# Work items of the Mamba stage moved to other steps: B and C sent at step 26, GpSimd's sums four steps behind the softplus, feed-forward products from step 20

**Profile.** The page is one execution under the profiler, slowest core; times in us unless marked ns, Lnnn a source line. Parts: engine busy times, 40 slices in busy tenths (PEclk is TensorE's granted clock), DMA queues, the critical chain, the costliest instruction groups (busy, mean ns, idle before and its releaser), DMA issues. The chain is left out here.

```text
span 2191.7 us, 35824 instructions
## 1 busy us (share of the span) xinstructions
PE 1746.0 (80%) x10792; PEld 1427.9 (65%) x10793; DVE 1683.2 (77%) x2951; ACT 976.4 (45%) x1539; POOL 1241.8 (57%) x759
## 2 busy tenths in 40 slices
PE   5379998994786888879788788877676379898996
PEld 5279898994354545546465565545556279898996
DVE  4757666665499998989989999998944757666665
ACT  1333333331455565656656665665432323332331
POOL 1246555555476666767666676766621246545555
PEclk9999999997888798999989999998587589999998
DMA  6244343343344444344444444444402344333342
GB/s 191 79 110 101 80 83 80 77 79 84 125 139 133 134 137 126 121 142 135 130 127 134 134 130 135 141 133 128 140 28 90 103 109 103 78 76 81 84 77 26
DMA packets 161030, 238.07 MB, mean 109 GB/s; under 512 B 29370, under 2 KB 85296, under 8 KB 160304
## 3 DMA queue, kind: packets, MB, share of 16 engines
q1 hardware_dynamic: 130096, 198.84, 28.7%
q0 software_dynamic: 30720, 36.53, 9.9%
HBM read 202.57 MB, written 38.34 MB: 110 GB/s over the span
## 5 line engine op out<-in xcount | busy, mean ns | idle before, releaser
L1317 POOL TENSOR_TENSOR m_dB<-m_DTU,m_BC 128x1024 f32<-128x1024 f32 x256 | 603.2, 2359 | 274.6 <-DVE PS L1404 233.1
L1404 DVE TENSOR_TENSOR_SCAN PS<-PS,m_ST,m_dB 128x512 f32<-128x512 f32 x512 | 629.4, 1275 | 80.2 <-POOL m_dB L1317 80.2
L1123 ACT ACTIVATE PS<-m_DT,m_A 128x512 f32<-128x512 f32 x512 | 332.6, 682 | 345.0 <-DVE m_ST L1418 344.5
L1114 PEld LDWEIGHTS PS<-keep_ident,m_G 128*128 128x128 f32 x2048 | 257.5, 153 | 183.7 <-DVE m_G L1411 121.2
L1114 PE MATMUL PS<-keep_ident,m_G 128*128 128x128 f32 x2048 | 307.1, 296 | 69.2 <-DVE m_G L1411 68.8
L1411 DVE TENSOR_TENSOR m_G<-PS,m_BC 128x512 f32<-128x512 f32 x512 | 341.6, 677 | 0.0
L605 PE MATMUL PS<-e_xh,e_wh 128*128 128x256 f32 x1008 | 294.1, 292 | 2.4 <-issue 2.1
L605 PE MATMUL PS<-e_xl,e_wh 128*128 128x256 f32 x1008 | 288.6, 286 | 0.0
L605 PE MATMUL PS<-e_xh,e_wl 128*128 128x256 f32 x1008 | 288.2, 286 | 0.0
L662 ACT ACTIVATE e_hh<-e_u 128x512 fp32r<-128x512 f32 x252 | 157.9, 633 | 284.6 <-DVE e_u L718 274.6
L623 PE MATMUL PS<-e_wh,e_hh 128*128 128x256 f32 x1008 | 281.0, 279 | 0.0
(11 more groups left out here) (205 smaller groups left out, 2946.3 us busy)
## 6 DMA issues: line engine op xcount, KB each, us to landing
m_BC<-bc_rows SPq DMA_DIRECT2D x512, 256.0 KB, 3.3
layer_raw<-w SPq DMA_DIRECT2D x64, 512.0 KB
xrows<-r_xn SPq DMA_DIRECT2D x16, 512.0 KB, 4.2
keep_X<-x SPq DMA_DIRECT2D x4, 1024.0 KB, 9.6
sums<-keep_X SPq DMA_DIRECT2D x4, 1024.0 KB, 11.1
out<-keep_X SPq DMA_DIRECT2D x4, 1024.0 KB, 11.0
keep_X<-sums SPq DMA_DIRECT2D x3, 1024.0 KB, 14.4
e_xin<-xrows,e_gix POOLq DMA_INDIRECT x160
```

What stands on the lines that cost most here:

```text
L1114: last = M(PS[:, B_Y + j, ts], G[:, n % NG, j, ts], C["ident"][:, :], is_transpose=True, start=False, stop=(s == DS - 1 and a == CTT - 1))
L1123: return nc.scalar.activation(out, in_, func, **kw)
L1317: G_.tensor_tensor(dB[:, s % 2, :, :], DTU[:, es, :], BC[:, s % NBC, 0:1, :].to_broadcast([P, 2, CT]), ALU.mult).then_inc(dB_ok, 1)
L1404: V.tensor_tensor_scan(state(n, j), state(n, j), dB[:, s % 2, j, :], ST[:, s, e:e + 1], ALU.mult, ALU.add).then_inc(scanned, 1)
```

**Timings so far.**

| what | value |
|---|---|
| time, median of 3 runs | 2192.8 us (2187.25 to 2198.31) |
| the profiled execution's own time | 2193.47 us |
| its span | 2191.7 us |
| busy over the span: PE, DVE, ACT, POOL | 80%, 77%, 45%, 57% |
| mean granted TensorE clock | 0.902 |
| busy from 600 to 1590 us (Mamba): PE, DVE, ACT, POOL | 795.31, 922.05, 602.57, 680.36 us |

**Task.**

```python
def mamba(xn, in_proj_w, conv_w, conv_b, x_proj_w, dt_proj_w, dt_proj_b, A_log, D, out_proj_w):
    xz = jnp.einsum('btd,ed->bte', xn, in_proj_w)
    x_in, z = jnp.split(xz, 2, axis=-1)
    ...
    x_conv = silu(sum(conv_w[:, k] * x_pad[:, k:k + t, :] for k in range(D_CONV)) + conv_b)
    x_dbl = jnp.einsum('bte,fe->btf', x_conv, x_proj_w)
    dt_low, B_ssm, C_ssm = x_dbl[..., :64], x_dbl[..., 64:80], x_dbl[..., 80:]
    dt = jax.nn.softplus(jnp.einsum('btr,er->bte', dt_low, dt_proj_w) + dt_proj_b)
    A = -jnp.exp(A_log)
    def step(h, inp):
        dt_t, B_t, C_t, u_t = inp
        h = h * jnp.exp(dt_t[..., None] * A) + (dt_t * u_t)[..., None] * B_t[:, None, :]
        return (h, jnp.einsum('bes,bs->be', h, C_t))
    ...
    y = (tm(ys) + x_conv * D) * silu(z)
    return jnp.einsum('bte,de->btd', y, out_proj_w)

x = x + mamba(rmsnorm(x), ...)
h = jnp.square(jax.nn.relu(jnp.einsum('btd,ed->bte', rmsnorm(x), c_fc_w)))
x = x + jnp.einsum('bte,de->btd', h, c_proj_w)
```

**Patch.** Only steps in the tables change, and SEND_AT. An entry is (TensorE, ScalarE, VectorE, GpSimd) and `_` is none. `add` and `du` are GpSimd's sum that ends the softplus and its product dt·u; `z` is the gate half of the input projection; `fc`, `q` and `pj` are the feed-forward's first products, squares and last products; `v` and `hr` make the norm ahead of it, `xa` adds to the residual. The two PSUM banks that items use alternate in the order of TensorE's steps, so they follow from the tables.

```diff
         LATE = {
-            ("dt", 2): (0, 1, _, _), ("dt", 3): (3, 4, _, _), ("sp", 1): (_, 6, _, _), ("add", 1): (_, _, _, 8),
-            ("du", 1): (_, _, _, 9), ("sz", 0): (_, 15, _, _), ("g", 0): (18, 19, _, _), ("g", 1): (18, 19, _, _),
+            ("dt", 2): (0, 1, _, _), ("dt", 3): (3, 4, _, _), ("sp", 1): (_, 6, _, _), ("add", 1): (_, _, _, 10),
+            ("du", 1): (_, _, _, 13), ("sz", 0): (_, 15, _, _), ("g", 0): (18, 19, _, _), ("g", 1): (18, 19, _, _),
             ("xn", 0): (_, 30, _, _),
         }
         EARLY = {
...
-            ("z", 1): (20, 21, _, _), ("dt", 0): (21, 22, _, _), ("dt", 1): (22, 23, _, _), ("z", 2): (23, 24, _, _),
-            ("sp", 0): (_, 24, _, _), ("add", 0): (_, _, _, 26), ("du", 0): (_, _, _, 27), ("z", 3): (28, 29, _, _),
+            ("dt", 0): (21, 22, _, _), ("dt", 1): (22, 23, _, _), ("sp", 0): (_, 24, _, _), ("z", 1): (26, 27, _, _),
+            ("add", 0): (_, _, _, 28), ("du", 0): (_, _, _, 30), ("z", 2): (29, 30, _, _), ("z", 3): (30, 31, _, _),
         }
         BACK = {
             ("g", 2): (1, 2, _, _), ("g", 3): (2, 3, _, _),
-            ("out", 0): (4, 5, _, _), ("out", 1): (6, 7, _, _), ("sq", 0): (_, 9, _, _), ("v", 0): (_, _, _, 11),
-            ("hr", 0): (_, 13, _, _), ("xa", 0): (_, _, _, 14), ("hT", 0): (15, 16, _, _), ("hT", 1): (16, 17, _, _), ("xa", 1): (_, _, _, 16),
-            ("fc", 0): (24, 25, _, _), ("fc", 1): (25, 26, _, _), ("q", 0): (_, 26, _, _), ("fc", 2): (26, 27, _, _),
-            ("fc", 3): (27, 28, _, _), ("q", 1): (_, 28, _, _), ("pj", 0): (29, 30, _, _), ("pj", 1): (30, 31, _, _),
+            ("out", 0): (4, 5, _, _), ("out", 1): (6, 7, _, _), ("sq", 0): (_, 8, _, _), ("v", 0): (_, _, _, 14),
+            ("hr", 0): (_, 14, _, _), ("xa", 0): (_, _, _, 16), ("hT", 0): (15, 16, _, _), ("hT", 1): (16, 17, _, _), ("xa", 1): (_, _, _, 18),
+            ("fc", 0): (20, 21, _, _), ("fc", 1): (23, 24, _, _), ("fc", 2): (24, 25, _, _), ("q", 0): (_, 25, _, _),
+            ("fc", 3): (25, 26, _, _), ("q", 1): (_, 26, _, _), ("pj", 0): (27, 28, _, _), ("pj", 1): (28, 29, _, _),
         }
...
-        SEND_AT = 22
+        SEND_AT = 26
```

**Outcome.** Faster: a run takes 3.0% less time than it did.

The changed kernel takes 2126.4 us (median of 4 runs, 2125.02 to 2129.35) against 2191.5 us of the kernel before, measured beside it: a ratio of 0.9702, 95% interval 0.9674 to 0.9729.

A forecast was written before the change was run, and what follows sets the result against it. VectorE was taken to set the Mamba stage's pace. 45 to 52 us of dB waits back and at most 2 us of gating waits, against 4 to 8 us of new waits, net about 43 us: 2150 us, between 2136 and 2172.

The forecast's parts named there:

- the gating's wait for TensorE: Mamba stage, gating: last projections end earlier but two gate products stand behind them; at most 2 of 9.2 us back.
- waits for GpSimd's dB: Mamba stage, VectorE's waits at step 8, near step 23 and the second add and du: 45 to 52 of 53.9 us back.
- The new waits: Mamba stage: 4 to 8 us lost, ScalarE having more in steps 14 and 24, TensorE less spare time in shorter turns.
- The rival: TensorE and ScalarE crowd at steps 23 to 31, VectorE waits about 7 us in seven turns: about 2198 us; slower 0.03.

**Why the prediction was right in its direction and too small.**

**The step that failed: the gating's wait for TensorE.** The forecast counted on 2 us at most there, since the two last projections moved forward but two gate products moved behind them, so that TensorE's work up to the turn's end is the same. Measured, the waits of the gating at the turns' starts and behind the last turn fell from 15.5 to 0.8 us: 14.7 us instead of 2. Two things were wrong. The forecast went by the 9.2 us of waits for TensorE up to 1600 us; 1.01 us of the same operation's idle time stand in another row, put down to issue, and 5.24 us come behind the last turn, at 1617 us, which that view leaves out. And equal work is not equal time: before, the first of the last projections stood one step behind ScalarE's square, TensorE was idle 1.92 us ahead of it (1.39 us in the last turn), and in three of the seven turns that have one it then ran at a lower granted clock, 4.67 to 5.77 us instead of 3.62 us. The gating behind these three waited 3.96, 4.17 and 5.24 us, behind the four fast ones 1.11 us at most. In the changed kernel the projection stands two steps earlier and all of these at turns' ends but the very last took 3.62 us; TensorE is still idle 1.06 us ahead of it in three turns, but that no longer reaches the gating.

Either half of the move is enough at the turns' starts. Where the projections were put behind the gate products again, with the square left early, three steps ahead of them, no wait at a turn's start came back, and 2.91 us instead of 0.81 stood behind the last turn. Where the last first-product and its square were put back too, one step ahead of the projection, 1.1 us at each of four turns' starts came back, at full clock. That far more than 2 us was there to be had is no chance of one trace: in three more kernels that leave these products at their old steps the waits were 15.2, 16.4 and 10.4 us, and with the products moved alone they were 0.8 us. Why the projection got the full clock in all six turns of the loop is not shown.

**The main cause of the 65 us was forecast rightly.** In the Mamba stage VectorE sets the pace, and its waits for GpSimd's dB were to give back 45 to 52 us of 53.9. They gave back 49.9 us: 21.8 behind the first add and du, 12.6 behind the second, 15.4 at the send, 0.1 elsewhere. The 4.2 us at two turns' starts behind a loop branch, which the forecast had counted among the 53.9, no table sets; 4.0 us of them are still there. Each part does its own share alone: with the send moved alone the kernel took 2177.5 us, with GpSimd's sums moved alone 2164.7 us, of 2191.6.

**The new waits had the right size, partly by luck, and another cause.** Forecast were 4 to 8 us, for ScalarE's fuller steps and TensorE's lack of spare time. Measured were 7.9: the gating in mid-turn waits 11.0 us instead of 3.8 for ScalarE, and scans 0.7 us. But it does not come evenly. It is 2.05 to 2.36 us in four turns where the first output projection ran slow (4.93 to 5.77 us) and 0.49 us where it took 3.62 us; in the last turn, where ScalarE has no work for a next turn, it is 0.44 us beside a projection of 4.99 us:

```profile
1100.71 0.60 ACT L1123 ACTIVATE m_XP<-PS 128x512 f32<-128x512 f32 x1 [3.94 <-PE PS L1083]
...
1137.34 1.23 DVE L1392 TENSOR_TENSOR m_YT<-PS,m_SZ 128x1024 f32<-128x1024 f32 x1 [2.05 <-ACT m_SZ L1123]
```

ScalarE waits 3.94 us for that projection and is behind until the silu at step 15; before, the same delay was spent by VectorE at the add. That the norm's step moved from 13 to 14 adds to it was not tried by itself.

**Some of the 65 us lies in stages that the change leaves alone.** The Mamba stage of the two profiled executions differs by 59.9 us, the medians by 65.1. The other stages took 1170.7 us in the trace before and 1162.9 us after, and in the six experiments' traces, with the same code there, between 1159.3 and 1169.3 us. The trace before has the slowest of eight. Nothing in the tables belongs to these stages, so this part is put down to the spread between traces; one trace of each kernel does not show more. With 14.7 us instead of 2 in the sum the forecast would have been 2137 us, inside its range. But it is not this part that put the time below the range: the stage's 59.9 us alone, taken from 2191.5, give 2131.6 us, already under 2136. The 59.9 us are the 56.8 of fewer waits, 2.1 of VectorE's own work and 1.0 that the table of waits leaves open.

**The rival, that TensorE and ScalarE crowd at steps 23 to 31, did not come.** With the products moved alone the stage was 8.7 us shorter: the gating's waits fell by 14.7 us, and 6.4 us net came back as waits for dB: 5.8 us more behind the first add, 4.1 us more near step 23 and 3.3 us less behind the second add.

**The parts do not just add up.** The stage is 14.1 us shorter with the send alone, 24.7 with the sums alone, 52.2 with both, 59.9 with all three. Without the send's part the moved sums left 18.4 us of waits near step 23, and longer waits of the gating than with it (27.5 against 18.8 us). Why the gating waits longer there is only partly seen: the first of the last projections ran slow in six of seven turns with the sums alone and in two with both.

**What to carry to other kernels.**

When one engine sets the pace and another feeds it from a double buffer, put the feeder's side jobs as far behind their input as a late input can slip, and not two in neighbouring slots: here a job of 2.36 us with 1.25 us of idle time per step costs nothing alone and 1.4 to 4.5 us with its neighbour and a late input. The runs moved the jobs later and apart together, but the rows of the kernel before tell the two prices apart. The wait behind the add is the feeder's idle time ahead of it less 1.2 to 1.3 us (3.69 us give 2.38, 2.18 give 0.86), so it is the price of the late input, 20.5 us over all turns. The wait behind the second job is 0.91 to 0.93 us in all fifteen places, however late the input was; those 13.8 us look like the price of the neighbour. Price a wait by all rows of the waiting operation, those put down to issue too, and up to its last one in the stage. Before a remainder is explained, compare the stages that the change leaves alone; here they differ by 11 us between traces of the same code.

**What the runs showed of the hardware.**

**One product's clock decides a wait three engines further on.** In the kernel before, the first output projection of a turn (16 matmuls of 128x256, four steps in) took 3.62 us at a granted clock of 1.00, and up to 5.40 us when TensorE was granted less (0.64 in that stretch). These are all seven turns that have one, with the wait of VectorE behind the add at step 8, three engines further on:

| projection, us | 4.54 | 3.62 | 4.94 | 4.29 | 3.62 | 3.62 | 5.40 |
|---|---|---|---|---|---|---|---|
| VectorE's wait, us | 2.61 | 0.78 | 3.01 | 2.38 | 0.78 | 0.79 | 3.59 |

It goes TensorE, ScalarE (which reads the projection ahead of its softplus), GpSimd's add, dB, VectorE. With the products moved alone the trace repeats it: six projections of 4.46 to 5.74 us with waits of 2.53 to 3.79 us, and one of 3.62 us with 0.78 us. In the changed kernel the add stands two steps later and VectorE's wait there is 0 in every turn, with five projections of 4.93 to 5.77 us among them. The stretches of TensorE in the kernel before (start:end, length, busy us with matmul count, then the granted clock behind the engines' columns): ahead of a slow and a fast output projection,

```profile
1118.00:1131.00 13.00, 8.71 (x28) 5.55 (x29) 13.00 (x20) 9.00 (x17) 7.97 (x5) 0.55 0.50 155
1246.00:1259.00 13.00, 8.69 (x46) 6.08 (x45) 13.00 (x19) 9.25 (x16) 7.95 (x5) 0.87 0.54 150
```

and ahead of a slow and a fast last projection:

```profile
1092.00:1098.00 6.00, 3.36 (x11) 1.68 (x11) 6.00 (x10) 4.29 (x7) 4.46 (x3) 0.79 0.28 103
1221.00:1227.00 6.00, 3.36 (x14) 1.59 (x13) 6.00 (x10) 3.04 (x5) 4.47 (x3) 1.00 0.32 111
```

TensorE was busy for as long ahead of the slow one as ahead of the fast one, 8.71 and 8.69 us of 13.00, and 3.36 and 3.36 of 6.00, and was granted 0.55 and 0.87 in one pair, 0.79 and 1.00 in the other. The work done in that time is not the same: 28 and 46 matmuls, 11 and 14. So the busy time of such a stretch alone doesn't tell the clock. It is a mix of two levels, 1.2 and 2.4 GHz; which one a turn gets changed from turn to turn with the same tables. The Trainium skill, "TensorE: Matmul & The Clock Gate", section "What's actually happening", says that the gate follows how busy the engine has been recently; the trace agrees so far that in the changed kernel, where TensorE is busy for 4.94 to 6.00 of 6.00 us ahead of the first of the last projections, all of them at turns' ends in the loop took 3.62 us, and that before, with 3.36 of 6.00 us, some did and some did not. Ahead of one of them and during it, in the changed kernel:

```profile
1052.00:1058.00 6.00, 6.00 (x24) 3.28 (x24) 6.00 (x10) 4.53 (x7) 4.73 (x3) 0.83 0.54 173
1058.00:1063.00 5.00, 5.00 (x27) 4.23 (x26) 5.00 (x8) 3.20 (x6) 4.76 (x4) 1.00 0.32 111
```

The Mamba stage's mean clock is no measure of it: 0.90 from 590 to 1550 us in both kernels.
